# Attention in a post-norm block on one core: the order of TensorE's instructions taken from a list-scheduling plan, and the row of ones awaited only by the first score

**Trace summary.** One profiled execution on the slowest core, in us unless ns is written; L12 is line 12 of the kernel. 1 busy time (PEld: TensorE's weight loads), 2 busy tenths in 40 slices (PEclk: granted clock), 3 DMA queues, 4 the chain that ended last, 5 costly groups with the idle time before them and its releaser, 6 DMA issues. The chain is left out here.

```text
span 3290.2 us, 50726 instructions
## 1 busy us (share of the span) xinstructions
PE 2917.3 (89%) x16538; PEld 1940.8 (59%) x16538; DVE 2240.0 (68%) x5663; ACT 1906.7 (58%) x3720; POOL 772.0 (23%) x700
## 2 busy tenths in 40 slices
PE   7888868999999999999999999999699986887880
PEld 6667744555555555555555555555377766776770
DVE  7999966877887788778888878886144443443433
ACT  4666623666666666666666666666454544443434
POOL 5777830000101000100001010001135551122120
PEclk9999967999999999999999999999799998998995
DMA  4666682143224314422432243140363213233116
GB/s 150 228 214 220 228 231 58 26 98 73 67 56 97 73 32 92 92 57 47 98 73 58 65 97 73 27 96 6 130 219 105 89 39 105 60 66 87 27 20 211
DMA packets 259635, 319.88 MB, mean 97 GB/s; under 512 B 70579, under 2 KB 157788, under 8 KB 258145
## 3 DMA queue, kind: packets, MB, share of 16 engines
q1 hardware_dynamic: 241760, 294.09, 31.6%
q0 software_dynamic: 17664, 23.19, 3.7%
HBM read 182.76 MB, written 143.95 MB: 99 GB/s over the span
## 5 line engine op out<-in xcount | busy, mean ns | idle before, releaser
L692 ACT ACTIVATE att_probs<-att_score_bank 128x512 f32<-128x512 f32 (+3 forms) x2560 | 1195.1, 540 | 657.7 <-PE att_score_bank L634 642.4
L725 DVE TENSOR_REDUCE att_partial_max<-att_max_bank 128x1 f32<-128x512 f32 x1536 | 1001.2, 683 | 164.5 <-PE att_max_bank L622 160.9
L622 PE MATMUL att_max_bank<-att_k_st,att_q_st 96*128 96x512 f32 (+3 forms) x2560 | 978.8, 405 | 72.6 <-DVE att_partial_max L725 40.5
L634 PE MATMUL att_score_bank<-att_q_st,att_k_st 98*128 98x512 f32 (+3 forms) x2560 | 927.9, 379 | 10.5 <-DMA att_q_st<-att_max_rows 5.0
L622 PEld LDWEIGHTS att_max_bank<-att_k_st,att_q_st 96*128 96x128 f32 x2560 | 480.5, 192 | 452.4 <-DVE att_partial_max L725 264.2
L729 DVE CUSTOM_DVE_ANT_0 att_edge_sum<-att_max_bank,att_edge 128x128 f32<-128x128 f32 (+3 forms) x1024 | 480.9, 482 | 181.8 <-PE att_max_bank L622 180.7
L634 PEld LDWEIGHTS att_score_bank<-att_q_st,att_k_st 98*128 98x128 f32 x2560 | 486.0, 191 | 150.0 <-ACT att_probs L692 66.9
L711 POOL TENSOR_SCALAR_AFFINE_SELECT att_probs<-att_probs 128x512 f32<-128x512 f32 x256 | 162.8, 637 | 1714.0 <-ACT att_probs L692 1714.0
L648 PE MATMUL att_acc_bank<-att_probs,att_v_st 128*32 128x512 f32 (+3 forms) x5120 | 544.9, 544 | 0.6 <-ACT att_probs L692 0.4
L648 PEld LDWEIGHTS att_acc_bank<-att_probs,att_v_st 128*32 128x32 f32 x5120 | 136.1, 110 | 263.3 <-ACT att_probs L692 132.9
L210 POOL TENSOR_TENSOR proj_op_low<-proj_turned,proj_op_high 128x512 fp32r<-128x512 f32 x192 | 273.9, 1457 | 58.9 <-ACT proj_op_high L332 58.5
(11 more groups left out here) (221 smaller groups left out, 3891.4 us busy)
## 6 DMA issues: line engine op xcount, KB each, us to landing
qk_parts<-proj_parts SPq DMA_DIRECT2D x64, 1024.0 KB, 4.7
att_q_st<-qk_parts SPq DMA_DIRECT2D x192, 256.0 KB, 4.4
att_k_st<-qk_parts SPq DMA_DIRECT2D x192, 256.0 KB, 6.4
v_tokens<-proj_v_tok SPq DMA_DIRECT2D x64, 256.0 KB, 4.4
att_v_st<-v_tokens SPq DMA_DIRECT2D x64, 256.0 KB, 7.1
exp_w<-in_ew SPq DMA_DIRECT2D x16, 1024.0 KB, 9.1
dispatched<-mix_empty_rows SPq DMA_DIRECT2D x8, 1036.0 KB, 13.8
exp_rows<-dispatched SPq DMA_DIRECT2D x16, 518.0 KB, 3.7
```

Source lines behind the costliest of these rows:

```text
L622: nc.tensor.matmul(max_ps[u % MAXB][:, 0:width], q_st[0:3 * L, n % QBUF, j, t * P:(t + 1) * P], k_st[0:3 * L, g % 2, kb, j, 0:width], star ...
L634: nc.tensor.matmul(score_ps[h % SCOREB][:, q0:CH], k_st[:, g % 2, kt // TT, j, (kt % TT) * P:(kt % TT + 1) * P], q_st[:, n % QBUF, j, q0:C ...
L692: nc.scalar.activation(probs[:, k % PROBS, j, q0:CH], score_ps[(HG * k + j) % SCOREB][:, q0:CH], ACT.Exp).then_inc(exped, 1)
L725: nc.vector.tensor_reduce(best, bank[:], AX.X, ALU.max).then_inc(unit_reduced, 1)
```

**Old kernel.**

| what | value |
|---|---|
| median of 3 runs | 3321.73 us (3318.75 to 3321.75) |
| the profiled execution's own time | 3291.78 us |
| its span | 3290.2 us |
| granted TensorE clock, mean | 0.948 |
| TensorE matmul busy | 2917.3 us, 89% |
| VectorE busy | 2240.0 us, 68% |
| ScalarE busy | 1906.7 us, 58% |
| first and last weigh matmul start | 496.7 and 2345.5 us |
| 700 to 1000 us: PE / DVE / ACT busy of 300 us | 292.18 / 239.95 / 203.17 us |

**Computes.**

```python
att = jnp.einsum('bhql,bhkl->bhqk', q_for_k, k_lat) * L ** (-0.5)
causal = jnp.tril(jnp.ones((T, T), dtype=bool))
att = jnp.where(causal[None, None], att, -jnp.inf)
att = jax.nn.softmax(att, axis=-1)
y_lat = jnp.einsum('bhqk,bhkl->bhql', att, v_lat)
```

**Change tried.** The plan `Order` simulates the three consumers (VectorE, ScalarE, GpSimd) and at each step takes the kind of work with the lowest price; its counts replace the fixed rules. Up to two key steps are weighed in a burst. VectorE divides a chunk's sums after all max units that stand ahead of the transposes (before: two units earlier). ScalarE reads a chunk's sums after the last score that stands ahead of its last weigh. The row of ones is set in two halves, and only the first score of the first and of the second slot waits for its half.

```diff
-PAIR = 2
-ACCS = 1
+BURST = 2
+GATHER = 2
+EVEN = 0.1
+JOIN = 0.1
-AHEAD = 3
-TURN_AFTER = 3
-MARGIN = 20
-FIRST_UNITS = 24
-DIVIDE_BACK = 2
+STORE_AFTER = 6
...
-MAXIMA_BEFORE = pace_maxima()
+class Order:
+    MODE, DRAIN = 0.112, 0.17
...
+    def starts(self):
+        free, tiled = self.now + self.MODE * self.tiled, self.now + self.MODE * (not self.tiled)
+        at = {}
+        u, h, w = self.u, self.h, self.w
+        if u < NU and chunk_of(*MU[u][:2]) - chunk_of(*KS[min(h, NS - 1) // HG][:2]) <= QBUF - 2:
+            at["unit"] = max(free, self.reduced[u - MAXB] if u >= MAXB else 0.0)
+        if h < NS and h // HG - PROBS < w:
...
+                at["score"] = max(free, self.exped[h - SCOREB] if h >= SCOREB else 0.0,
+                                  self.rows[chunk_of(s, c)] if first else 0.0)
...
+    def step(self):
+        at = self.starts()
+        backlog = {"unit": max(self.vector - self.now, 0.0), "score": max(self.scalar - self.now, 0.0)}
+        if self.tiled and "weigh" in at and self.burst < BURST and at["weigh"] - self.now <= JOIN:
+            pick = "weigh"
+        elif not self.tiled and "turn" in at and at["turn"] <= self.now + 0.05:
+            pick = "turn"
+        else:
+            price = {}
+            for kind, start in at.items():
+                price[kind] = start - self.now
+                if kind in backlog:
+                    price[kind] += EVEN * backlog[kind]
+                if kind == "weigh":
...
+                    few = k - self.w < GATHER and self.w + GATHER < NK
+                    price[kind] += 0.5 * few + 0.3 * max(0.0, 1.1 - backlog["unit"]) + 0.3 * max(0.0, 1.0 - backlog["score"])
+                if kind == "turn":
+                    price[kind] -= 0.1
+            pick = min(price, key=price.get)
...
+    def unit(self, start):
...
+        self.now = start + columns / 2400 + 0.02
+        ready = self.now + self.DRAIN + 0.02
+        wait = 0.13 if on_diagonal(u) and ready > self.vector else 0.0
+        self.vector = max(self.vector, ready) + wait + columns / 960 + 0.07
+        self.reduced[u] = self.vector + 0.135
...
+                self.queue = max(self.queue, self.vector + 0.1) + 5.0
+                self.rows[UNITS_THROUGH.index(u + 1) if u + 1 == NU else n - 1] = self.queue + 2.0
...
+ORDER = Order()
...
-        def divide_after(n):
-
-            units = MAXIMA_BEFORE[turn_after(n)]
-            return units - DIVIDE_BACK if units < NU else NU + 4
...
+        def read_after(n):
+
+            return ORDER.scores_before_weighing[LAST_STEP[n] - 1] - 1
...
             pe.wait_ge(consts_in, 32)
-            pe.wait_ge(ones_set, 1)
...
+                if h < NS and h in (0, HG * FIRST_STEP[NC]):
+                    pe.wait_ge(ones_set, 1 if h == 0 else 2)
+                if h < NS:
+                    score(h)
...
-            nc.gpsimd.memset(k_st[3 * L:3 * L + 2].bitcast(F32), 1.0).then_inc(ones_set, 1)
+            nc.gpsimd.memset(k_st[3 * L:3 * L + 2, 0].bitcast(F32), 1.0).then_inc(ones_set, 1)
+            pool.wait_ge(ones_set, 1)
...
+                if k == FIRST_STEP[1]:
+                    pool.wait_ge(masked, TT)
+                    nc.gpsimd.memset(k_st[3 * L:3 * L + 2, 1].bitcast(F32), 1.0).then_inc(ones_set, 1)
+                    pool.wait_ge(ones_set, 2)
...
-                while divided < CHUNKS and divide_after(divided) == u + 1:
+                while divided < CHUNKS and ORDER.units_before_turn[divided] == u + 1 < NU:
```

More of the change, by code:

```diff
@@ L428, with unit_columns, first_query, on_diagonal @@
 CHUNKS = SLOTS * NC
-PAIR = 2
-ACCS = 1
-MAXB = 4
-SCOREB = 3
+BURST = 2
+GATHER = 2
+EVEN = 0.1
+JOIN = 0.1
+MAXB, SCOREB = 4, 3
 PROBS = 3
 QBUF = 6
-AHEAD = 3
-TURN_AFTER = 3
-MARGIN = 20
-FIRST_UNITS = 24
-DIVIDE_BACK = 2
+STORE_AFTER = 6
 def chunk_of(s, c):
     return s * NC + c
+def unit_columns(u):
+    s, c, j, t, kb = MU[u]
+    return CH if kb < c else (t + 1) * P
+def first_query(k):
+    s, c, kt = KS[k]
+    return max(kt - TT * c, 0) * P
+def on_diagonal(u):
+    return MU[u][4] == MU[u][1]
 FIRST_STEP = [KS.index((n // NC, n % NC, 0)) for n in range(CHUNKS)]
@@ L448 @@
 UNITS_THROUGH = [1 + max(u for u in range(NU) if chunk_of(*MU[u][:2]) == n) for n in range(CHUNKS)]
[L451 to L480, removed]
@@ L483, with __init__, weigh, score @@
-MAXIMA_BEFORE = pace_maxima()
+class Order:
+    MODE, DRAIN = 0.112, 0.17
+    def __init__(self):
+        self.units_before_score = [0] * NS
+        self.scores_before_weighing = [0] * NK
+        self.units_before_weighing = [0] * NK
+        self.scores_before_turn = [0] * CHUNKS
+        self.units_before_turn = [0] * CHUNKS
+        self.weighed_before_turn = [0] * CHUNKS
+        self.now, self.tiled, self.burst = 0.0, False, 0
+        self.u = self.h = self.w = self.turned = 0
+        self.vector = self.scalar = self.pool = self.queue = 0.0
+        self.reduced, self.exped, self.weighed = [0.0] * NU, [0.0] * NS, [0.0] * NK
+        self.masked, self.read, self.divided = {}, {}, {}
+        self.rows, self.parts_due = {}, []
+        while self.h < NS or self.w < NK or self.turned < CHUNKS:
+            self.step()
+    def starts(self):
[5 more added lines that the diff above has]
+        if h < NS and h // HG - PROBS < w:
+            s, c, kt = KS[h // HG]
+            first = h % HG == 0 and kt == 0
+            if not first or chunk_of(s, c) in self.rows:
+                at["score"] = max(free, self.exped[h - SCOREB] if h >= SCOREB else 0.0,
+                                  self.rows[chunk_of(s, c)] if first else 0.0)
+        if w < NK and HG * (w + 1) <= h:
+            s, c, kt = KS[w]
+            n = chunk_of(s, c)
+            if kt or n == 0 or n - 1 in self.divided:
+                at["weigh"] = max(tiled, self.exped[HG * w + HG - 1], self.masked.get(w, 0.0),
+                                  self.divided[n - 1] if kt == 0 and n else 0.0)
+        if self.turned in self.read:
+            at["turn"] = max(free, self.read[self.turned])
+        return at
+    def step(self):
[12 more added lines that the diff above has]
+                if kind == "weigh":
+                    k = self.w
+                    while k < NK and HG * (k + 1) <= self.h and self.exped[HG * k + HG - 1] <= self.now + 0.9 * (k - self.w) + 0.3:
+                        k += 1
+                    few = k - self.w < GATHER and self.w + GATHER < NK
[3 more added lines that the diff above has]
+            pick = min(price, key=price.get)
+        start = at[pick]
+        if pick == "weigh":
+            self.weigh(start)
+        elif pick == "unit":
+            self.unit(start)
+        elif pick == "score":
+            self.score(start)
+        else:
+            self.turn(start)
+    def weigh(self, start):
+        k = self.w
+        self.scores_before_weighing[k], self.units_before_weighing[k] = self.h, self.u
+        self.burst = self.burst + 1 if self.tiled else 1
+        self.tiled = True
+        self.now = start + (CH - first_query(k)) / 600 + 0.03
+        self.weighed[k] = self.now + self.DRAIN
+        n = chunk_of(*KS[k][:2])
+        if k + 1 == LAST_STEP[n]:
+            self.scalar = max(self.scalar, self.weighed[k]) + 0.49
+            self.read[n] = self.scalar + 0.16
+        self.w += 1
+    def unit(self, start):
+        u, columns = self.u, unit_columns(self.u)
+        self.tiled = False
+        self.now = start + columns / 2400 + 0.02
[3 more added lines that the diff above has]
+        self.reduced[u] = self.vector + 0.135
+        n = chunk_of(*MU[u][:2])
+        if u + 1 == UNITS_THROUGH[n]:
+            self.vector += 0.2
+            self.parts_due = [(u + 1, 0.17), (u + 2, 0.27), (u + 3, 0.2)]
+        while self.parts_due and (u >= self.parts_due[0][0] or u + 1 == NU):
+            self.vector += self.parts_due.pop(0)[1]
+            if not self.parts_due:
+                self.queue = max(self.queue, self.vector + 0.1) + 5.0
+                self.rows[UNITS_THROUGH.index(u + 1) if u + 1 == NU else n - 1] = self.queue + 2.0
+        self.u += 1
+    def score(self, start):
+        h, k = self.h, self.h // HG
+        columns = CH - first_query(k)
+        self.units_before_score[h] = self.u
+        self.tiled = False
+        self.now = start + columns / 2400 + 0.02
+        slot_free = self.weighed[k - PROBS] if k >= PROBS else 0.0
+        self.scalar = max(self.scalar, self.now + self.DRAIN + 0.04, slot_free) + columns / 1400 + 0.12
+        self.exped[h] = self.scalar + 0.16
+        s, c, kt = KS[k]
+        if h % HG == HG - 1 and kt >= TT * c:
+            self.pool = max(self.pool, self.exped[h] + 0.1) + 0.64
+            self.masked[k] = self.pool + 0.05
+        self.h += 1
+    def turn(self, start):
+        n = self.turned
+        self.scores_before_turn[n], self.units_before_turn[n], self.weighed_before_turn[n] = self.h, self.u, self.w
+        self.tiled = False
+        self.now = start + 0.5
```

(55 more changed lines are left out.)

**Outcome.** The kernel now needs 2.9% less time.

The kernel takes 3222.87 us (median of 4, 3220.2 to 3225.26), against 3320.24 us before (median of 4, 3313.63 to 3321.75): a ratio of 0.971, 95% interval 0.9693 to 0.9727, about 97 us less. Almost all of it lies in the attention. In the traces its first weigh starts at 494.5 us (496.7 before), its last at 2247.1 us (2345.5 before), 96 us less between them. Why it did is open; no measured run of that kernel was as short.

The account below looks back on a forecast made before the run. The prediction took TensorE to bound the attention, with only its gaps to win: 3321.7 us less 20 (waits for VectorE), 5 (hidden short gaps) and 5 (start) gives about 3292 us, range 3245 to 3345 us.

Parts of the forecast that it names:

- TensorE bounds the attention and only its gaps can be won: In the attention's middle 300 us TensorE is busy for 292; the change removes no columns, so only gaps can be won.
- VectorE's early division makes TensorE wait, and half of the 40.3 us of waits is won, 20 us: From 500 us on, TensorE waits 40.3 us for VectorE behind chunk divisions; dividing later wins half, 20 us.
- Another 5 us for gaps that a busy TensorE hides: In the attention, short gaps hidden while TensorE counts as busy: another 5 us won.
- Bursts cost as before: In the attention, bursts stay at two key steps: 0.35 us from the last score, 1.86 us for the burst, unchanged.
- The units can begin some 8 us sooner, and the start brings 5 us: At the start, TensorE's units no longer wait for the memset and begin some 8 us sooner; 5 us counted as won.
- The strongest way to the other side, maxima that land late at each chunk, 3388 us: Each of 64 chunks' first scores waits 1.5 us for late maxima: about 3388 us; slower by over 0.2%, chance 0.27.

**Why the prediction was wrong on the size.**

The change saved 97 us; 30 us were forecast (3292 us), and 3222.87 us lies below the range of 3245 to 3345 us. The main cause of the outcome is that TensorE, which bounds the attention, lost its waits for VectorE and its runs of short matmuls (those of 128 or 256 columns). About half, 46 us, came from the later division: moved alone in the old order, it gave 3273.55 us against 3319.4 us. The other 51 us came from max units and bursts (the weighs of one or two key steps in a row) planned together: the plan's units alone, with the late division, gave 14 us more, the plan's bursts alone cost 20 us, both gave 51 us.

- *TensorE bounds the attention and only its gaps can be won:* right. In the middle 300 us it went from 292.18 to 299.34 us busy, and no matmul was taken off.
- *VectorE's early division makes TensorE wait, and half of the 40.3 us of waits is won, 20 us:* the mechanism was right, the size was not, and the half had no reason behind it. All but 4.8 us of these waits went with the late division alone, and the time fell by 46 us. A wait costs more than its row: the matmul behind a wait is late as well (in one place before, 0.33 us to the next start instead of 0.235 us), and gaps too short to show as idle went too. Over the twelve slots from the third to the fourteenth (a slot is a sequence and four heads) these waits fell by 28.1 us with the late division, the distances between the starts of TensorE's matmuls by 35.8 us, the time by 34.6 us.
- *Another 5 us for gaps that a busy TensorE hides:* this is the step that failed. Instead, 51 us came on top of the late division, from such gaps. With the division late, TensorE was 298.06 us busy of 300 us, which by that view left 2 us to win. But the starts of its matmuls, over the twelve slots, were 91.4 us further apart than their columns ask for, and 36.1 us after the change: 55 us less, of which 14 us went into more bursts and dearer transposes. The prediction named such gaps and put 5 us on them without adding up the distances between starts: a full score or unit is 0.40 us long in the trace and the next starts after 0.235 us, so a matmul that is up to 0.16 us late shows no idle time. The Trainium skill says in "Perfetto Trace Analysis", section "Identifying the Most-Contended Engine", that matmul busy time is not a good measure of the distance to the roofline; the trace agrees, with 298.06 and 297.45 us busy in two kernels that are 22 us apart.
- *Where the hidden 51 us lay:* in runs of short matmuls, which wait for their weight loads and for ScalarE's banks, and in short waits for VectorE and ScalarE. Four scores of 128 columns in a row took 0.81 us where their columns need 0.30 us. One unit put ahead of every score took these runs away (39.4 us in twelve slots to 0) and brought 22 us, but the excess of a unit behind a full score rose from 14.5 to 32.0 us. The planned order has both small, -1.8 and 13.5 us.
- *Bursts cost as before:* about, each; but there are 351 instead of 320. In twelve slots the bursts, with the ways into and out of them and the excess of the first distance behind them, rose from 432 to 442 us, and the transposes cost 4 us more. The gaps won elsewhere, 91 us, cover it and leave the 76 us by which these slots became shorter.
- *The units can begin some 8 us sooner, and the start brings 5 us:* it brings nothing measurable. With the ones in one piece and awaited first, the planned order took 3222.59 us. The prediction took the end of the issue of the constants' DMA for its landing: after the change that issue ends at 457.43 us, and the first unit waits for the landing until 464.37 us, 2.5 us sooner than before counted from the memset's start. The first score waits for the DMA of its maxima either way (488.33 and 489.05 us). And the second memset, now in the first slot, goes with a new wait of TensorE of 5.49 us, which no term of the prediction had.
- *The strongest way to the other side, maxima that land late at each chunk, 3388 us:* it did not happen. Counted in the order, the units done beyond a chunk's need at its first score fell only from 74, 53, 33 and 22 to 67, 50, 32 and 21 in the regular slots, and TensorE has no wait for the maxima's DMA from 500 us on among its rows.

What stays open is which rule of the plan brings the last 28 us, from the 3251.18 us with one unit ahead of every score and the late division to 3222.87 us.

**What to carry to other kernels.**

Judge headroom of a pipelined TensorE by the distance between starts against the columns, and by the work that the other engines get done in a stretch, not by its busy share. An engine that serves TensorE should not take up work that isn't ready while banks wait for it: moving one division behind two reductions was worth 46 us here. Where two consumers share TensorE, place short matmuls between long ones and place all kinds of work together; here the units' part of the plan gave 14 us, the bursts' part cost 20 us, and both gave 51 us. Before work is moved into a busy stretch, look at what runs beside it there: the second memset went with a wait of 5.5 us.

**What the runs showed of the hardware.**

A weight load for a score of 128 keys lasts 0.19 us in the trace, and two such loads start 0.108 us apart at the closest; a 128-column matmul holds TensorE for as little as 0.06 us. In the old order with the division moved alone, the distances between the starts of scores of 128 columns fall into three groups over the whole attention: 0.06 us where the second one's load began with the first score (32 of 141), 0.17 us where it began that much later and waited for no other engine (32), and 0.24 us or more where the load waited for a score bank of ScalarE (77). Behind a 512-column unit the load is hidden, and the next start can follow at the usual 0.235 us. The Trainium skill says in "TensorE: Matmul & The Clock Gate", section "Architectural detail: the array is 16× 32×32, not 1× 128×128", that TensorE's queue can pull weight loads ahead of matmuls in flight; the trace agrees, where a load for short scores starts at 1481.94 us, 0.23 us ahead of the first of them at 1482.17 us, while a unit streams.

A GpSimd memset can go with a long stall of VectorE. In the changed kernel a memset of 6.92 us ran from 499.81 to 506.73 us; VectorE's cast of the maxima, 0.16 us in the median, began in it at 500.71 us, took 6.05 us and ended 0.03 us behind it. The planned order with the early division shows the same, 6.05 us. With the plan's bursts and the old units no cast fell into the second memset (496.98 to 503.90 us), and none took over 0.38 us. VectorE's reductions of the max banks ran beside a memset at their usual 0.68 to 0.69 us (at 500.12 us in the changed kernel). That the memset held the cast is read from these coincidences; no run tested it alone.
